# Attention scores as a running sum over key blocks, with weight rings of two

**Profile.** One profiled execution on the slowest core, in us unless ns is written; L12 is line 12 of the kernel. 1 busy time (PEld: TensorE's weight loads), 2 busy tenths in 40 slices (PEclk: granted clock), 3 DMA queues, 4 the chain that ended last, 5 costly groups with the idle time before them and its releaser, 6 DMA issues. The chain is left out here.

```text
span 3458.6 us, 52182 instructions
## 1 busy us (share of the span) xinstructions
PE 3008.2 (87%) x17704; PEld 1627.1 (47%) x17704; DVE 2326.5 (67%) x4702; ACT 1646.2 (48%) x2175; POOL 1675.4 (48%) x1746
## 2 busy tenths in 40 slices
PE   5777866988989998999988989899889898989898
PEld 2223223444445864444447744444458544444477
DVE  6436335886886558877875667868856688777654
ACT  4774863444545335455543344455443344454431
POOL 0000005677755228677662256776642376776521
PEclk9998987999999999999999999999999999999999
DMA  2000012001000111001000120010001200100011
GB/s 57 2 11 1 3 26 55 17 20 25 17 12 19 41 54 26 15 22 30 7 16 28 41 53 16 20 28 14 10 19 46 56 17 17 32 20 10 4 33 48
DMA packets 87078, 85.36 MB, mean 25 GB/s; under 512 B 17824, under 2 KB 64032, under 8 KB 86816
## 3 DMA queue, kind: packets, MB, share of 16 engines
q1 hardware_dynamic: 86816, 82.02, 9.2%
HBM read 36.35 MB, written 2.10 MB: 11 GB/s over the span
## 5 line engine op out<-in xcount | busy, mean ns | idle before, releaser
L1128 ACT ACTIVATE probs<-banks 128x1024 f32<-128x1024 f32 (+1 forms) x512 | 496.2, 969 | 508.6 <-PE banks L1229 494.1
L1050 POOL TENSOR_TENSOR prob_sum<-prob_sum,probs 128x512 f32<-128x512 f32 (+3 forms) x640 | 679.2, 1061 | 27.6 <-POOL prob_sum L1050 17.3
L917 DVE TENSOR_TENSOR prob_sum<-prob_sum,probs 128x512 f32<-128x512 f32 (+3 forms) x640 | 577.5, 903 | 132.0 <-POOL probs L1038 59.9
L1249 PE MATMUL banks<-probs,values 128*64 128x512 f32 (+3 forms) x2560 | 508.1, 493 | 0.0
L563 DVE TENSOR_REDUCE earlier<-banks 128x1 f32<-128x512 f32 x512 | 328.0, 681 | 131.0 <-PE banks L765 130.4
L1057 POOL TENSOR_TENSOR mixed<-mixed,recip 128x512 f32<-128x512 f32 x128 | 169.9, 1327 | 446.3 <-ACT recip L661 446.3
L765 PE MATMUL banks<-k_hi,q_hi 64*128 64x512 f32 (+3 forms) x1536 | 321.8, 415 | 64.2 <-DVE maxima L565 17.8
L565 DVE CUSTOM_DVE_ANT_0 unused<-banks,causal 128x128 f32<-128x128 f32 (+3 forms) x512 | 229.4, 484 | 168.0 <-PE banks L765 159.3
L522 POOL TENSOR_TENSOR swapped<-swapped,sin 128x512 f32<-128x512 f32 x160 | 222.2, 1389 | 209.3 <-DMA swapped<-raw 209.2
L1219 PE MATMUL banks<-q_hi,k_hi 64*128 64x512 f32 (+2 forms) x1536 | 289.8, 400 | 38.8 <-PEq L436 15.2
L960 DVE TENSOR_TENSOR probs<-banks,mixed 128x1024 f32<-128x1024 f32 x128 | 156.7, 1224 | 243.0 <-ACT mixed L1153 114.8
(11 more groups left out here) (184 smaller groups left out, 5053.9 us busy)
## 6 DMA issues: line engine op xcount, KB each, us to landing
swapped<-raw SPq DMA_DIRECT2D x640, 64.0 KB, 2.0
wgu<-in_wg_dram SPq DMA_DIRECT2D x64, 128.0 KB, 2.1
wgu<-in_wu_dram SPq DMA_DIRECT2D x64, 128.0 KB, 2.3
wd<-in_wd_dram SPq DMA_DIRECT2D x64, 128.0 KB, 2.3
shift<-maxrow SPq DMA_DIRECT2D x256, 2.0 KB
wq<-in_wq_pairs_dram SPq DMA_DIRECT2D x4, 512.0 KB, 3.6
wo<-in_wo_pairs_dram SPq DMA_DIRECT2D x4, 512.0 KB, 3.6
mixed<-in_x_dram SPq DMA_DIRECT2D x2, 512.0 KB, 5.0
```

Of the source, the lines that this page charges most:

```text
L917: dve.tensor_tensor(to, to, m.probs[s % PROBS][:, 0, column:column + HALF - q0], ALU.add).then_inc(m.s_add_v, 1)
L1050: pool.tensor_tensor(to, to, m.probs[s % PROBS][:, 1, column:column + HALF - q0], ALU.add).then_inc(m.s_add_p, 1)
L1128: act.activation(to[:, :, q0:HALF], scores[:, :].rearrange("p (k q) -> p k q", k=2)[:, :, q0:HALF], ACT.Exp, scale=1.0 / math.sqrt(HD)).th ...
L1249: mm = pe.matmul(heads[i * HD:(i + 1) * HD, q0:HALF], m.values[k_slot(kh)][:, (kt + x) % 4, g * HD:(g + 1) * HD], probs[:, i, column:colum ...
```

**Starting point.**

| what | before |
|---|---|
| time, median of 3 runs | 3463.84 us (3463.18 to 3467.03) |
| the profiled execution: time, span | 3460.29 us, 3458.6 us |
| TensorE busy, granted clock | 3008.2 us (87%), 0.956 |
| VectorE, ScalarE, GpSimd busy | 2326.5 us (67%), 1646.2 us (48%), 1675.4 us (48%) |
| VectorE busy between 700 and 800 us (attention of the first layer) | 83.75% |
| TensorE busy between 1900 and 2000 us (experts of the second layer) | 97.52% |

**Computes.**

```python
L, H, NH, NKV, HD, FF, E, K = (4, 128, 16, 4, 64, 256, 8, 2)
...
    q = q * c + _rot_half(q) * sn
    k = k * c + _rot_half(k) * sn
    k = jnp.repeat(k, rep, axis=1)
    v = jnp.repeat(v, rep, axis=1)
    scores = jnp.einsum('bhqd,bhkd->bhqk', q, k) / jnp.sqrt(jnp.asarray(HD, x.dtype))
    scores = scores + causal_bias
    attn = jax.nn.softmax(scores, axis=-1)
    out = jnp.einsum('bhqk,bhkd->bhqd', attn, v)
...
for l in range(L):
    res = x
    h = _rms(x, ln1_w[l])
    h = _attention(h, wq[l], wk[l], wv[l], wo[l], cos, sin, causal_bias)
    x = jnp.clip(res + h, -100.0, 100.0)
    res = x
    h = _rms(x, ln2_w[l])
    h = _moe(h, wr[l], wg[l], wu[l], wd[l])
    x = jnp.clip(res + h, -100.0, 100.0)
```

**Modification.** Of consecutive key blocks of a pair the kernel now multiplies the difference: the scores stay in PSUM from step to step, and each step adds the products with (this block minus the block before). The maximum is subtracted once, by a product that starts the sum at the first block, and once more for the last 128 queries of the second block of a double step, which gets a sum of its own and 128 columns in place of 256; the exponential of a double step reads 768 elements in place of 1024. GpSimd makes the differences after the rotary step of a key, ScalarE and VectorE split them; the last block of a key half is carried to the next half. The low parts of the keys are kept for the last block alone. The weight rings of the expert stage have two slots, not four; the gate and up weights are loaded anew once they are split, the down weights apart from them, and the transfers of the next layer's units stand at other places among the loads. VectorE's coarse maxima write their unused elementwise result into the bank they read.

```diff
-WRING = 4
+WRING = 2
...
+def first_column(s):
+    return min(column for _, _, column in products(s))
 def products(s):
     q0 = first_query(s)
     if is_double(s):
-        return [(0, q0, 0), (1, q0 + P, q0 + P)]
+        return [(0, q0, q0), (1, q0 + P, q0 - P)]
...
-    spans = [HALF - first_query(s) * (not is_double(s)) for s, _ in slots]
+    spans = [HALF - first_column(s) for s, _ in slots]
...
-    return m.k_hi[k_slot(unit[1])][:, unit[2], :], m.k_lo[k_slot(unit[1])][:, unit[2], :]
+    return m.k_hi[k_slot(unit[1])][:, unit[2], :], None
+def differences_of(m, unit):
+    slot, gp = k_slot(unit[1]), unit[2]
+    return m.d_hi[slot][:, gp, :], m.d_lo[slot][:, gp, :], m.last_lo[slot][:, gp, :]
...
-    sp.dma_start(m.wd[:, i, :, :], d["wd"][layer, e].rearrange("(j p) c -> p j c", p=P)).then_inc(m.s_expert[i], 16)
-def swap(sp, m, r):
+def load_down(sp, m, d, layer, v):
+    i, e = v % WRING, VISITS[v][1]
+    sp.dma_start(m.wd[:, i, :, :], d["wd"][layer, e].rearrange("(j p) c -> p j c", p=P)).then_inc(m.s_down_load[i], 16)
...
-        sp.wait_ge(m.s_rotated, r - ROPES + 1)
+        before = plan.ropes[r - ROPES]
+        sp.wait_ge(m.s_low if before[0] == "key" else m.s_rotated, r - ROPES + 1)
...
+    if plan.ropes[r][0] == "key":
+        kh, gp = plan.ropes[r][1:3]
+        k = plan.key_number(r)
+        pool.wait_ge(m.s_rotated, r + 1)
+        if kh % 2 == 0:
+            if k:
+                pool.wait_ge(m.s_diff, 2 * k)
+            pool.tensor_copy(m.carry[:, gp, :], rotated[:, HALF - P:HALF]).then_inc(m.s_carry, 1)
+        pool.tensor_tensor(m.swapped[r % ROPES][:, P:HALF], rotated[:, P:HALF], rotated[:, 0:HALF - P], ALU.subtract).then_inc(m.s_diff, 1)
+        if kh % 2:
+            if plan.keys_carried(r):
+                pool.wait_ge(m.s_carry, plan.keys_carried(r))
+            pool.tensor_tensor(m.swapped[r % ROPES][:, 0:P], rotated[:, 0:P], m.carry[:, gp, :], ALU.subtract).then_inc(m.s_diff, 1)
+        else:
+            pool.tensor_copy(m.swapped[r % ROPES][:, 0:P], rotated[:, 0:P]).then_inc(m.s_diff, 1)
...
+def high_step(act, m, plan, r):
+    if plan.ropes[r][0] == "key":
+        k = plan.key_number(r)
+        act.wait_ge(m.s_diff, 2 * (k + 1))
+        act.copy(differences_of(m, plan.ropes[r])[0], m.swapped[r % ROPES][:, :]).then_inc(m.s_diff_high, 1)
...
-    dve.tensor_tensor(lo, m.rotated[r % ROPES][:, :], hi.bitcast(F32), ALU.subtract).then_inc(m.s_low, 1)
+    if plan.ropes[r][0] == "query":
+        dve.tensor_tensor(lo, m.rotated[r % ROPES][:, :], hi.bitcast(F32), ALU.subtract).then_inc(m.s_low, 1)
+    else:
+        k = plan.key_number(r)
+        step_hi, step_lo, last_lo = differences_of(m, plan.ropes[r])
+        if plan.ropes[r][1] % 2 == 0:
+            dve.wait_ge(m.s_carry, plan.keys_carried(r))
+        dve.tensor_tensor(last_lo, m.rotated[r % ROPES][:, HALF - P:HALF], hi[:, HALF - P:HALF].bitcast(F32), ALU.subtract).then_inc(m.s_last_low, 1)
+        dve.wait_ge(m.s_diff_high, k + 1)
+        dve.tensor_tensor(step_lo, m.swapped[r % ROPES][:, :], step_hi.bitcast(F32), ALU.subtract).then_inc(m.s_low, 1)
...
-                dve.tensor_tensor_reduce(out=m.unused[i][:, 0:keys], in0=bank[:, 0:keys], in1=m.causal[:, HALF - keys:HALF],
+                dve.tensor_tensor_reduce(out=bank[:, 0:keys], in0=bank[:, 0:keys], in1=m.causal[:, HALF - keys:HALF],
...
-                    transfers(sp, m, plan, {13: next_units()[0:5], 14: next_units()[5:7], 15: next_units()[7:14]}.get(v, ()))
-                sp.wait_ge(m.s_down_unit, FCH * (v - WRING + 1))
+                    transfers(sp, m, plan, {11: next_units()[0:5], 12: next_units()[5:7], 13: next_units()[7:8]}.get(v, ()))
+                sp.wait_ge(m.s_w_lo, v - WRING + 1)
                 load_expert(sp, m, d, layer, v)
+                if v > WRING:
+                    sp.wait_ge(m.s_down_unit, FCH * (v - WRING))
+                    load_down(sp, m, d, layer, v - 1)
+            sp.wait_ge(m.s_down_unit, FCH * (len(VISITS) - WRING))
+            load_down(sp, m, d, layer, len(VISITS) - 1)
             if not last:
-                transfers(sp, m, plan, next_units()[14:])
+                transfers(sp, m, plan, next_units()[8:])
...
-                q0 = 0 if is_double(s) else first_query(s)
+                q0 = first_column(s)
...
+                for r in ropes_at(s - HIGH_LAG):
+                    high_step(act, m, plan, r)
...
+                    high_step(act, m, plan, ropes)
...
-                    ready = max(plan.rope_count(("query", h)), *(plan.rope_count(("key", 2 * b + x, gp)) for x in range(qc + 1)), 0)
-                    if ready:
-                        pe.wait_ge(m.s_low, ready)
+                    ropes = [plan.rope_count(("query", h)), *(plan.rope_count(("key", 2 * b + x, gp)) for x in range(qc + 1))]
+                    if max(ropes):
+                        pe.wait_ge(m.s_low, max(ropes))
+                    if max(ropes[1:]):
+                        pe.wait_ge(m.s_last_low, plan.key_number(max(ropes[1:])))
                     if plan.shifts_until(h):
                         pe.wait_ge(m.s_shift[shift_slot(h)], 2 * 16 * plan.shifts_until(h))
                 if s:
                     pe.wait_ge(m.s_probs, s)
-                kh = k_slot(kh)
-                terms = ((m.k_hi[kh], m.q_hi[slot]), (m.k_hi[kh], m.q_lo[slot]), (m.k_lo[kh], m.q_hi[slot]))
-                blocks = [(kt, HALF // 2, 0), (kt + 1, HALF // 2, HALF // 2)] if is_double(s) else [(kt, first_query(s), first_query(s))]
-                for x, (stationary, moving) in enumerate(terms):
-                    for t, q0, column in blocks:
-                        for i in range(2):
-                            rows = slice(HD * i, HD * (i + 1))
-                            pe.matmul(scores[:, i * HALF + column:i * HALF + column + HALF - q0], stationary[rows, gp, t % 4 * P:(t % 4 + 1) * P],
-                                      moving[rows, q0:HALF], start=(x == 0 and t == kt), stop=False, skip_group_check=True)
-                for i in range(2):
-                    rows = slice(HD * i, HD * (i + 1))
-                    if is_double(s):
-                        shift = m.shift[h % SHIFTS][rows, HALF // 2:HALF].unsqueeze(1).broadcast_to([HD, 2, HALF // 2])
-                        to = scores[:, i * HALF:(i + 1) * HALF].rearrange("p (k q) -> p k q", k=2)
-                    else:
-                        shift = m.shift[h % SHIFTS][rows, blocks[0][1]:HALF]
-                        to = scores[:, i * HALF + blocks[0][1]:(i + 1) * HALF]
-                    mm = pe.matmul(to, m.shift_one[rows, :], shift, start=False, stop=True, skip_group_check=True)
+                kh, t = k_slot(kh), kt % 4
+                q_hi, q_lo, rows_of = m.q_hi[slot], m.q_lo[slot], [slice(HD * i, HD * (i + 1)) for i in range(2)]
+                def seed(q0, column):
+                    for i, rows in enumerate(rows_of):
+                        pe.matmul(scores[:, i * HALF + column:i * HALF + column + HALF - q0], m.shift_one[rows, :], m.shift[h % SHIFTS][rows, q0:HALF],
+                                  start=True, stop=False, skip_group_check=True)
+                def add_products(terms, q0, column):
+                    for stationary, moving in terms:
+                        for i, rows in enumerate(rows_of):
+                            mm = pe.matmul(scores[:, i * HALF + column:i * HALF + column + HALF - q0], stationary[rows, :], moving[rows, q0:HALF],
+                                           start=False, stop=True, skip_group_check=True)
+                    return mm
+                keys = slice(t * P, (t + 1) * P)
+                step_hi, step_lo = m.d_hi[kh][:, gp, keys], m.d_lo[kh][:, gp, keys]
+                if kt == 0:
+                    seed(0, 0)
+                mm = add_products(((step_hi, q_hi), (step_hi, q_lo), (step_lo, q_hi)), first_query(s), first_query(s))
+                if is_double(s):
+                    q0, column = products(s)[1][1:3]
+                    k_hi, k_lo = m.k_hi[kh][:, gp, HALF - P:HALF], m.last_lo[kh][:, gp, :]
+                    seed(q0, column)
+                    mm = add_products(((k_hi, q_hi), (k_hi, q_lo), (k_lo, q_hi)), q0, column)
...
-    m.k_lo = [m.sb(f"k_lo{i}", [P, NKV // 2, HALF], F32R) for i in range(K_RING)]
+    m.d_hi = [m.sb(f"d_hi{i}", [P, NKV // 2, HALF], F32R) for i in range(K_RING)]
+    m.d_lo = [m.sb(f"d_lo{i}", [P, NKV // 2, HALF], F32R) for i in range(K_RING)]
+    m.last_lo = [m.sb(f"last_lo{i}", [P, NKV // 2, P], F32R) for i in range(K_RING)]
+    m.carry = m.sb("carry", [P, NKV // 2, P])
     m.w_hi = [m.q_hi[3][:, :], m.q_hi[4][:, :], m.k_hi[0][:, 1, :]]
-    m.w_lo = [m.q_lo[3][:, :], m.q_lo[4][:, :], m.k_lo[0][:, 1, :]]
-    m.h_hi, m.h_lo = m.k_hi[1:], m.k_lo[1:]
+    m.w_lo = [m.q_lo[3][:, :], m.q_lo[4][:, :], m.d_lo[0][:, 1, :]]
+    m.h_hi, m.h_lo = m.d_hi[1:], m.d_lo[1:]
```

(36 more changed lines are left out.)

**After the run.** Run time went up by 1.2%.

| what | before | after |
|---|---|---|
| time, median of 4 runs | 3463.98 us (3463.18 to 3467.03) | 3507.60 us (3504.35 to 3515.35) |
| ratio after to before, 95% interval | | 1.0125 (1.0107 to 1.0143) |
| the profiled execution: time, span | 3460.29, 3458.6 us | 3510.25, 3508.3 us |
| granted clock, mean of the span | 0.956 | 0.931 |
| attention of the four layers, first to last exponential | 541.5, 538.9, 539.1, 542.0 us | 544.6, 539.6, 537.1, 542.3 us |

The kernel became 44 us slower. The last two rows, read from the starts of the exponentials in the two traces, say where: the expert stage grew by 16.5, 15.6 and 16.3 us in the three layers that prepare a next one, 48 us of the spans' 49.7 us, and attention, which by the prediction's sum was to become shorter by some 26 us a layer (153 us less 32 and 18, over four layers), did not move.

What follows compares the result with a forecast made beforehand. The prediction took score products and exponential in turn to bound each attention step. It took 153 us off, gave back 32 (differences), 18 (VectorE) and 20 (expert stage), net 83 us: 3381 us, range 3325 to 3435 us.

Steps and rivals of the forecast that it cites:

- the gain counted on in attention: Attention of four layers: 153 us off the path, less 32 and 18 us taken back; some 26 us a layer.
- The removals themselves: Attention, per layer: fewer maximum products save 26 us, narrower double steps 5.5 us, shorter exponentials 7 us; 153 us over four layers.
- What leaves the score products therefore leaves the path: Attention steps: products and exponential run in turn, other work fits beside the exponential, so removed product time shortens the step.
- the 38 counted on: Attention, a layer: the gain before anything is taken back, 153 us over four layers.
- VectorE was charged with 18 us in all: Attention: VectorE, at 84% busy, holds the coarse maxima's banks longer against a shorter step; 18 us taken back.
- The differences of keys: Attention: three more GpSimd operations per key block and a waiting ScalarE copy; 1 us for each of 32 keys, 32 us.
- The expert stage: Between layers: the shallow ring delays expert 12's load, its split and the rotary work; about 7 us in three layers, 20 us.
- The forecast way to end slower: ScalarE stalls 4 us at 32 keys (128 us), experts lose 45 us, VectorE 18 us: about 3502 us; slower had chance 0.10.

**Why the prediction was wrong.**

It forecast 3381 us and the kernel took 3507.6. The main cause of the measured outcome is the pair of weight rings cut to two slots, with loads and rotary swaps in one queue that runs in order: put alone on the kernel before, the rings and their order of loads took 3502.1 us against 3463.5, a ratio of 1.0111, of the whole change's 1.0125. The other cause of the miss is that the gain counted on in attention did not arrive: 540.4 us a layer before, 540.9 after, where some 26 us less was forecast.

- *The removals themselves* were right. A pair of 512-column products was priced at 0.23 us and a step without units went from 2.31 to 2.08 us; the shorter exponentials gave 6.6 us a layer (7 predicted). The score products fell by 21.8 us a layer and not by 31.5.
- *"What leaves the score products therefore leaves the path"* is the step that failed. The rule says that any time taken out of the score products shortens the step by as much; it holds in steps where nothing else is due. With 20 us a layer of the maximum's products left out of the kernel before and nothing added, only 6 us a layer arrived in attention (3432.8 us in all against 3463.5, not the 3383 that 81 us would give). In the changed kernel without its differences of keys, attention stood 8.5 us a layer below the kernel before, of the 38 counted on. With the products left out, TensorE came later to the next scores by 9 us a layer. Its waits in front of coarse products, for banks that VectorE still read, account for at most 5.7 us of that; they grew by 23 us over four layers, and in the changed kernel by 36 (28.6 to 37.5 us a layer), where VectorE was charged with 18 us in all. Steps that ran at half of TensorE's clock in either kernel became 4 us a layer longer; the two parts may overlap. That the transfer failed is shown; how the loss divides is shown only in part.
- *The differences of keys* were charged at 32 us, and cost about 30: without them the changed kernel took a ratio of 1.0039 in place of 1.0125. The size of this term was right, its way only in part: the predicted wait of ScalarE for the differences themselves was 4.6 us in the second layer's attention, while ScalarE's wait for rotated queries, whose rotary work stands behind the differences on GpSimd and which the prediction did not name, rose by 10.8 us there. That the sizes agree is partly luck.
- *VectorE's writes into the banks* (the unused result of the coarse maxima, which the change puts into PSUM) had no term. On the kernel before they cost 10 us (1.0032); the read of the accumulator went from 81 to 139 ns, 13.5 us a layer of VectorE's time.
- *The expert stage* had the right chain, swap before load before split before rotary work before gate, with 7 us a layer; it measured 13.7 us with the rings alone and 16.1 us in the whole change. This term was mis-sized: 20 us for three layers, and 48 measured. The prediction named one load and one split, while in the trace two splits waited for two loads (27.7 and 7.5 us) and three gates were late, by 10.1, 3.2 and 4.2 us. Moving the swaps to later loads left the time where it was (3512.0 us), so what costs is the shallow ring and not this one choice of place.
- *The forecast way to end slower* gave 3502 us, near the measured time, partly by chance: its 15 us a layer for the expert stage were right (16.1), its 4 us for each key (128 us) far too much, and it let the attention gain stand in full.

The parts do not add up by plain addition. They were measured on different sides of the change, and the new places among the steps that the change gives the units (coarse products, projections, output product) are worth 49 us to it: with the old places the changed kernel took 3551.7 us. How much of the attention loss is VectorE's pace, how much GpSimd's, under the changed kernel itself, was not separated; returning the coarse maxima to SBUF in the changed kernel was not tried, nor were rings of four or the two-slot order of loads with more slots.

TensorE's clock was not the main cause of the slower time, but it had a part that the prediction left at nothing. Its mean fell from 0.956 to 0.931; the rings alone, at 0.951, lost 39 us, and the kernel with fewer products of the maximum was faster at 0.946. Within attention the time at half clock (1.2 GHz) rose from 33 to 36 us a layer to 59 to 71 us. Steps whose score products met it took 2.9 us a layer more than the median of their kind at full clock before the change, and 7.7 us after, so about half of the score products' missing 10 us is clock (an estimate from the two traces). In the expert stage half clock rose from 8 to 9 us a layer to 26 to 28, and with the rings alone to 22 to 25, so a part of the rings' price was paid behind the wait. What the clock cost outside the score products was not isolated.

**What to carry to other kernels.**

A chain "product, exponential, product" is the path only in the steps in which no in-order engine meets another wait; before pricing a removal, count the steps without units apart, and ask which engine would be the next to hold the buffers. Lags counted in steps are times for the engine that must keep them: when steps become shorter, fixed work on GpSimd or VectorE that was just ready can become a wait (with products left out and nothing added, ScalarE came 3.4 us a layer later to finished scores). Memory taken from a ring to pay for a change is paid in the stage that uses the ring, and where loads share an in-order queue with transfers that wait for compute, ask whether the ring is deep enough to bridge that wait: four slots were here, two were not.

**What the runs showed of the hardware.**

- With its elementwise output in PSUM in place of SBUF, a masked maximum on VectorE took little longer itself (746 to 754 ns for 512 elements), but the accumulator's read after it 139 ns in place of 81.
- Less work for TensorE came with a lower granted clock: 0.956 before, 0.946 with products left out and nothing else, 0.931 with the whole change. Less work is not needed for it: with the rings alone TensorE ran the same 17,704 products, waited longer, and was granted 0.951. The clock page of the Trainium skill (TensorE: Matmul & The Clock Gate, What's actually happening) says that the throttled state is the default and activity releases it; the direction agrees. No run here shows whether less work lowers the clock without more idle time.
